# Attention over a batch of 32 graphs in float32: a different order of work before the first batch and after the last

### What is the reference?

```python
q = heads(x @ Wq + bq); k = heads(x @ Wk + bk); v = heads(x @ Wv + bv)   # x: (32, 256, 384), 6 heads of 64
scores = einsum('bhqd,bhkd->bhqk', q, k) / sqrt(64)
probs = softmax(scores + where(adj, 0.0, -9e15))                        # adj: (32, 256, 256)
ctx = einsum('bhqk,bhkd->bhqd', probs, v)                               # heads joined to 384
out = layernorm(x + ctx @ Wf + bf)
```

### What was edited?

The weights of q and k are loaded in six chunks of 128 columns in place of two of 128 and two of 256, and 19 in place of 12 matmuls on zeros run ahead of the first projection. Batch 0's scores of the first two pairs of heads come ahead of v's projection, and those of the third pair between its two halves; batch 0's v goes through other banks of PSUM. VectorE makes batch 0's `qk_lo`, `wv_hi` and `wf_lo`. After slot 30 a written-out end takes the place of the slots: the output product of batch 29 runs as soon as its context is split; batch 31's probabilities are transposed on TensorE, head by head, and copied out of PSUM by ScalarE in place of blocks and DMAs; batch 30's blocks are moved to another buffer, so that they don't wait for the context of batch 29; and the last batch is stored in two halves. The loop's own code is as it was. The diff, cut to its core:

```diff
-WARMING = 12
+WARMING = 19
...
-PARTS = [("q", FIRST), ("k", FIRST), ("q", OTHERS), ("k", OTHERS), ("v", ALL), ("f", ALL)]
...
+PARTS = [(kind, slice(c * P, (c + 1) * P)) for c in range(C) for kind in "qk"]
+PARTS += [("v", slice(0, H)), ("f", slice(0, H))]
+V_PART, F_PART = 2 * C, 2 * C + 1
...
+        moved_late = blocks[1]
+        turned = probsT[:].rearrange("p k i h j b -> p (k i h j b)").rearrange("p (h k j t) -> p h k j t", h=HEADS, k=J, j=J)
+        ident = sb("ident", [P, P])
         ctx_hi = sb("ctx_hi", [P, C, T], F32R)
         ctx_lo = sb("ctx_lo", [P, C, T], F32R)
+        late_hi, late_lo = qk_hi[:, :, 0, :], qk_lo[:, :, 0, :]
...
                 wait(sp, blocks_done, after, apart=True)
-                wait(sp, c_mm[1], n)
+                if isinstance(n, int) and n == B - 2:
+                    to = moved_late
+                    sp.wait_ge(moved[1 - par], moves(n - 1, 1 - par))
+                else:
+                    to = probsT
+                    wait(sp, c_mm[1], n)
                 for i in range(QUADS):
                     for r in range(QUADS):
-                        sp.dma_start(probsT[r * BLOCK:(r + 1) * BLOCK, :, i].rearrange("p k h j b -> p k (h j b)"),
...
             load_w(0)
             load_xT(0, 0)
             load_w(1)
-            sp.dma_start(bcol[:], bias_cols).then_inc(bcol_in, 16)
             load_w(2)
             load_w(3)
             load_w(4)
+            sp.dma_start(bcol[:], bias_cols).then_inc(bcol_in, 16)
+            load_w(5)
+            load_w(V_PART)
+            load_xT(1, 1)
             load_adj(0, 0)
             sp.dma_start(bf_rows[:], bf.to_broadcast((P, H))).then_inc(bf_in, 16)
...
-            load_xT(1, 1)
-            load_w(5)
+            load_w(F_PART)
             load_adj(1, 1)
             load_xT(2, 0)
+            sp.dma_start(ident[:], eye).then_inc(ident_in, 16)
             run(sp, slot)
-            for par in range(2):
-                sp.wait_ge(stored[par], 16 * (B // 2))
+            n = B - 1
+            load_x(n - 1, 1 - n % 2)
+            store(n - 3, 1 - n % 2)
+            load_x(n, n % 2)
+            store(n - 2, n % 2)
+            store(n - 1, 1 - n % 2)
+            for j in range(J):
+                sp.wait_ge(normed[j], B)
+                sp.dma_start(out[n:n + 1].rearrange("b (j p) d -> p (b j) d", p=P)[:, j], y[n % 2][:, j]
+                             ).then_inc(stored[n % 2], 16)
+            sp.wait_ge(stored[0], 16 * (B // 2))
+            sp.wait_ge(stored[1], 16 * (B // 2) + 16)
...
+                to = bank_c[:, j * 512:j * 512 + H] if isinstance(n, int) and n == 0 else bank_s[3 + j][:, 0:H]
+                product3(to,
...
-                    wait(pe, v_done[0], s + 1)
+                    if v_here:
+                        wait(pe, v_done[0], s + 1)
...
-                    wait(pe, v_done[1], s + 1)
+                    if v_here:
+                        wait(pe, v_done[1], s + 1)
...
-                pe.wait_ge(w_hi_done, 1)
-                project("q", 0, 0, gates=[(x_hi_done, 1), (qk_lo_done, 1), (x_lo_done, 1)])
-                pe.wait_ge(qk_lo_done, 2)
+                pe.wait_ge(qk_w_hi_done, 1)
+                project("q", 0, 0, gates=[(x_hi_done, 1), (qk_w_lo_done, 1), (x_lo_done, 1)])
+                pe.wait_ge(qk_w_lo_done, 2)
                 project("k", 0, 0).then_inc(qk_mm[0], 1)
-                pe.wait_ge(qk_lo_done, 3)
-                project("q", 1, 0)
-                pe.wait_ge(qk_lo_done, 4)
-                project("k", 1, 0).then_inc(qk_mm[1], 1)
-                project("q", 2, 0)
-                project("k", 2, 0).then_inc(qk_mm[2], 1)
-                project_v(0, 0, 0, gates=[(w_hi_done, 5), (x_lo_done, 1), (vf_lo_done, 1)])
+                for c in range(1, C):
+                    pe.wait_ge(qk_w_lo_done, 2 * c + 1)
+                    project("q", c, 0)
+                    pe.wait_ge(qk_w_lo_done, 2 * c + 2)
+                    project("k", c, 0).then_inc(qk_mm[c], 1)
+                scores(0, 0)
+                scores(0, 1)
+                project_v(0, 0, 0, gates=[(v_w_hi_done, 1), (x_lo_done, 1), (v_w_lo_done, 1)])
+                scores(0, 2)
                 project_v(0, 1, 0)
...
-                if has(s):
+                if has(s) and (not isinstance(s, int) or s > 0):
...
+            def turn_head(h, to):
+                pe.wait_ge(probs_done[h], B)
+                if h < 4:
+                    pe.wait_ge(masked[to], B)
+                else:
+                    pe.wait_ge(turned_out, h - 3)
+                for kc in range(J):
+                    for j in range(J):
+                        at = (kc * J + j) * P
+                        last = pe.transpose(bank_s[to][:, at:at + P], probs[:, h, j, kc * P:(kc + 1) * P], ident[:])
+                last.then_inc(turned_mm, 1)
+            def late_context(c, to, source, of):
+                for kc in range(J):
+                    for e in range(2):
+                        h = 2 * c + e
+                        last = pe.matmul(to[e * D:(e + 1) * D], of[:, kc, h * D:(h + 1) * D], source(kc, h),
+                                         start=(kc == 0), stop=(kc == J - 1))
+                if c > 0:
+                    last.then_inc(c_mm[c - 1], 1)
+            def end():
+                n = B - 1
+                for c in range(C):
+                    scores(n, c)
+                for part in range(2):
+                    pe.wait_ge(ctx_lo_done[part], n - 1)
+                for j in range(J):
+                    pe.wait_ge(masked[j], B)
+                    late_product(n - 2, j, ctx_hi, ctx_lo)
+                pe.wait_ge(ident_in, 16)
+                for h in range(3):
+                    turn_head(h, 2 + h)
+                pe.wait_ge(moved[1 - n % 2], moves(n - 1, 1 - n % 2))
+                for j in range(J):
+                    pe.wait_ge(v_done[j], n)
+                for c in range(C):
+                    late_context(c, bank_c[:, c * T:(c + 1) * T],
+                                 lambda kc, h: moved_late[:, kc, :, h].rearrange("p i j b -> p j i b"), v[1 - n % 2])
+                for h in range(3, HEADS):
+                    turn_head(h, (5, 2, 3)[h - 3])
+                for j in range(J):
+                    pe.wait_ge(v_done[j], B)
+                for c in range(C):
+                    pe.wait_ge(turned_out, max(2 * c + 2, (3, 3, 4)[c]))
+                    late_context(c, bank_s[4][:, c * T:(c + 1) * T] if c < 2 else bank_s[5][:, 0:T],
+                                 lambda kc, h: turned[:, h, kc].rearrange("p j t -> p (j t)"), v[n % 2])
+                for part in range(2):
+                    pe.wait_ge(ctx_lo_done[part], n)
+                for j in range(J):
+                    pe.wait_ge(y_done[j], n - 1)
+                    late_product(n - 1, j, ctx_hi, ctx_lo)
+                for part in range(2):
+                    pe.wait_ge(ctx_lo_done[part], B)
+                for j in range(J):
+                    pe.wait_ge(turned_out, 5 + j)
+                    late_product(n, j, late_hi, late_lo)
             opening()
             run(pe, slot)
+            end()
...
             def opening():
-                for i in range(5):
-                    high(i)
+                for i in range(2 * C):
+                    high(i, qk_w_hi_done)
                 act.wait_ge(bcol_in, 16)
                 for c in range(C):
                     qk_out(0, c)
                     qk_high(0, c)
-                high(5)
-                for j in range(J):
-                    copy_v(0, j, 0)
                 x_high(1, 1)
+                for h in range(4):
+                    exps(0, h)
+                copy_v(0, 0, 0)
+                exps(0, 4)
+                exps(0, 5)
+                copy_v(0, 1, 0)
+                for c in range(C):
+                    qk_out(1, c)
+                    qk_high(1, c)
+                    if c == 0:
+                        x_high(2, 0)
+                for j in range(J):
+                    copy_v(1, j, 1)
+                high(F_PART, f_w_hi_done)
             def slot(s, par, after):
+                if isinstance(s, int) and s == 0:
+                    return
...
+            def head_out(h, at):
+                act.wait_ge(turned_mm, h + 1)
+                act.wait_ge(c_mm[1], B - 2)
+                act.copy(turned[:, h].rearrange("p k j t -> p (k j t)"), bank_s[at][:]).then_inc(turned_out, 1)
...
+            def end():
+                n = B - 1
+                for part in range(2):
+                    ctx_high(n - 2, part)
+                for h in range(HEADS):
+                    exps(n, h)
+                for h in range(3):
+                    head_out(h, 2 + h)
+                for part in range(2):
+                    ctx_high(n - 1, part)
+                for h in range(3, HEADS):
+                    head_out(h, (5, 2, 3)[h - 3])
+                for part in range(2):
```

(195 more changed lines are left out.)

### Where does the old version spend its time?

How to read it: one execution, slowest core, us unless ns; L and a number is a source line. 1 busy time by engine, 2 the same in 40 slices (tenths; PEclk the granted TensorE clock), 3 DMA queues, 4 the chain that set the end, 5 groups by cost and what they waited for, 6 DMA issues and landing times.

```text
span 618.3 us, 15133 instructions
## 1 busy us (share of the span) xinstructions
PE 589.4 (95%) x4818; PEld 537.1 (87%) x4818; DVE 469.2 (76%) x1576; ACT 403.8 (65%) x1222; POOL 475.1 (77%) x423
## 2 busy tenths in 40 slices
PE   8799999999999999999999999999999999999555
PEld 7789999999898999989899998989999899999543
DVE  3476777787878788787878878887887977778753
ACT  5787666678666667866666786666678666667400
POOL 1898788878788887878888787888978788897521
PEclk9999999999999999999999999999999999999788
DMA  7045556665556566656556655655666565556543
GB/s 251 31 98 148 143 159 158 165 160 153 147 156 157 156 164 161 155 145 156 157 157 163 163 151 146 159 157 156 163 169 148 148 156 154 163 134 155 138 117 102
DMA packets 70295, 93.07 MB, mean 151 GB/s; under 512 B 10496, under 2 KB 66176, under 8 KB 70272
## 3 DMA queue, kind: packets, MB, share of 16 engines
q1 hardware_dynamic: 70272, 92.78, 57.2%
HBM read 29.82 MB, written 12.58 MB: 69 GB/s over the span
## 4 chain that ended last, share of the span: by engine, by line
PE 89%; POOL 4%; SPq 2%; DVE 2%; DMA 1%; issue 1%; ACT 0%; POOLq 0%
PE bank_s L231 63%; PE bank_c L295 15%; PE bank_s L277 11%; SPq L190 2%; DMA wv_raw<-wv_dram 1%; POOL qk_lo L616 1%; POOL probs L604 1%; DVE probs L473 1%; POOL xT_lo L587 1%; POOL wf_lo L593 0%; POOL wv_lo L593 0%; DMA probsT<-blocks 0%; DVE blocks L493 0%; SPq L174 0%; DVE ctx_lo L485 0%
## 5 line engine op out<-in xcount | busy, mean ns | idle before, releaser
L604 POOL TENSOR_TENSOR probs<-probs,inv 128x512 f32<-128x512 f32 x192 | 195.9, 1041 | 93.9 <-DVE inv L480 93.9
L378 ACT ACTIVATE probs<-probs,least 128x256 f32<-128x256 f32 x384 | 190.8, 499 | 14.5 <-DVE least L473 14.4
L473 DVE CUSTOM_DVE_ANT_0 probs<-bank_s,mask 128x256 f32<-128x256 f32 x384 | 140.3, 414 | 38.6 <-PE bank_s L277 38.6
L493 DVE STREAM_TRANSPOSE blocks<-probs 128x512 f32<-128x512 f32 x192 | 133.7, 701 | 36.4 <-POOL probs L604 36.4
L616 POOL TENSOR_TENSOR qk_lo<-qk,qk_hi 128x512 fp32r<-128x512 f32 x96 | 128.6, 1353 | 12.3 <-ACT qk_hi L401 12.2
L414 ACT COPY v<-bank_s 128x384 f32<-128x384 f32 x64 | 27.6, 482 | 154.8 <-PE bank_c L295 151.4
L295 PE MATMUL bank_c<-probsT,v 128*64 128x256 f32 x768 | 92.1, 390 | 5.0 <-DMA probsT<-blocks 5.0
L231 PE MATMUL bank_s<-xT_hi,wq_hi 128*128 128x256 f32 x288 | 84.0, 293 | 4.0 <-POOL xT_lo L587 1.5
L295 PEld LDWEIGHTS bank_c<-probsT,v 128*64 128x64 f32 x768 | 53.3, 139 | 37.4 <-issue 9.6
L231 PE MATMUL bank_s<-xT_hi,wk_hi 128*128 128x256 f32 x288 | 80.8, 281 | 0.0
L231 PE MATMUL bank_s<-xT_lo,wk_hi 128*128 128x256 f32 x288 | 80.7, 280 | 0.0
(11 more groups left out here) (57 smaller groups left out, 1425.7 us busy)
## 6 DMA issues: line engine op xcount, KB each, us to landing
probsT<-blocks SPq DMA_DIRECT2D x512, 96.0 KB, 2.1
xT_raw<-xT_dram SPq DMA_DIRECT2D x32, 384.0 KB, 3.2
resid<-x_dram SPq DMA_DIRECT2D x32, 384.0 KB, 4.6
out_dram<-y SPq DMA_DIRECT2D x32, 384.0 KB, 5.0
adj_in<-adj_dram SPq DMA_DIRECT2D x32, 64.0 KB, 2.8
wv_raw<-wv_dram SPq DMA_DIRECT2D x1, 576.0 KB, 6.8
wf_raw<-wf_dram SPq DMA_DIRECT2D x1, 576.0 KB, 7.8
wq_raw<-wq_dram SPq DMA_DIRECT2D x1, 384.0 KB, 5.3
```

The source lines that it names most:

```text
L378: e = act.activation(probs[:, h, j, :], probs[:, h, j, :], ACT.Exp, bias=least[:, h, j:j + 1], scale=-1.0, accum_out=total[:, h, j:j + 1])
L473: m = dve.tensor_tensor_reduce(probs[:, h, j, :], bank_s[h][:, j * T:(j + 1) * T], mask[par][:, j, :], -SCALE, LEAST_START, ALU.add, ALU.m ...
L493: t = dve.transpose(blocks[par][:, :, :, h].rearrange("p k r j b -> p j (k r) b"), probs[:, h].rearrange("p j (m a) -> p j m a", a=BLOCK))
L604: pool.tensor_tensor(probs[:, h], probs[:, h], inv[:, h, :].unsqueeze(2).to_broadcast((P, J, T)), ALU.mult).then_inc(probs_done[h], 1)
```

### How long did it take before?

| | |
|---|---|
| time, median of 3 runs | 619.98 us (619.88 to 621.79) |
| time of the profiled execution | 620.09 us |
| its span in the trace | 618.3 us |
| TensorE busy | 589.4 us (95%) |
| VectorE, ScalarE, GpSimd busy | 76%, 65%, 77% |
| chain that ended last, by engine | TensorE 89%, GpSimd 4%, DMA queue 2%, VectorE 2% |
| granted TensorE clock | 0.986 on average |

### What was expected?

Between its ends the kernel was taken as bound by TensorE (busy 19.93 of 20 us), so only the ends could gain: 5 us opening plus 11 us end, 16 us, giving 604 us; range 599 to 610 us.

### Faster or slower?

New time over old: 0.9697, so faster.

| | before | after |
|---|---|---|
| time, median | 619.93 us (4 runs, 619.08 to 621.79) | 602.16 us (4 runs, 601.22 to 602.86) |
| profiled execution: time, span | 620.09 us, 618.3 us | 602.86 us, 601.1 us |
| TensorE busy | 589.4 us (95%) | 588.3 us (98%) |
| granted clock, mean | 0.986 | 0.994 |

The ratio is 0.9697 (95% interval 0.9677 to 0.9717): 3.0% or 18.8 us faster. Of the 17.2 us between the two spans, 16.1 us are idle time of TensorE; its busy time falls by 1.1 us, though transposes and matmuls on zeros were added, as less of it runs at a low clock.

What follows compares the result with a forecast made beforehand.

Steps and rivals of the forecast that it cites:

- the opening: Before the loop: TensorE waits of 2.96 and 0.96 us go, smaller weight chunks give an estimated 1 us; about 5 us.
- the end: After the loop: 21.4 us of gains less 10.2 us of added work on the path, about 11 us.
- The move off the path: Last batch: the move between the contexts ending at 590.46 and starting at 603.12 goes, winning 12.7 us.
- the earlier output product: At the end: the first output product starts near 577.5 instead of 582.03 us, winning 4.5 us.
- the clock: At the end: output product and last context, slow before, run at full pace, winning 2 and 2.2 us.
- The transposes: Last batch: 24 transposes added on TensorE at 0.23 us each, costing 5.6 us.
- The tail: At the end: batch 30's output product costs 3.6 us on the path, VectorE's back-to-back layer norms about 1 us.
- a later wait on GpSimd: Possible miss in the opening: a later wait on GpSimd gives its gain back, +4 us.
- The rival that the loop falls into a worse phase: In the loop: earlier start makes TensorE wait 0.7 us in each of 28 batches, 20 us, 624 us; slower: chance 0.02.

### Why was the prediction right, and where its terms were off?

The prediction was 604 us, 5 us from the opening and 11 us from the end. The kernel took 602.16 us, inside the range of 599 to 610. The gain has the cause that was named, idle and slow time of TensorE at the two ends, but it is shared out otherwise: with the changed end alone the kernel was 15.3 us (13.7 to 17.0) faster, with the changed opening alone 3.0 us (1.6 to 4.6). The opening was counted 2 us too high and the end 4 us too low, so that the total came closer than its parts; that is luck.

**The main cause: the last batch's probabilities no longer go through DMAs.** Before, 12.7 us passed from one context's end at 590.46 us to the next one's start at 603.12 us, for 16 DMA issues and the landing of the last, and TensorE filled only 4.9 us of them, with batch 30's output product; now 12 transposes lie there and take 1.46 us together. With blocks and DMAs put back for that batch alone the kernel took 613.63 us, and 11.8 us of the 18.8 us were lost: the wait came back, and with it the low clock behind it (0.50 from 595 to 600 us, a context of 5.39 us instead of 2.8). What is left of the end's gain, 3.5 us (15.3 - 11.8), comes with the rest of the new order, which no run takes apart: the output product of batch 29 starts 4.3 us after the last scores in place of 8.7.

**The move off the path, the earlier output product, the clock: right.** The 12.7 us between the contexts, 4.5 us for the earlier product (4.4 measured), and the 2 and 2.2 us for work that had run at a low clock were all there; the granted clock is 1.00 from the last scores to the last product in the changed kernel, where it was 0.56 to 0.77 in three stretches of it before.

**The transposes: too dear by 2.7 us.** The prediction priced one at half a pair of context matmuls, 0.23 us, 5.6 us for 24. The timeline has 12 in 1.40 us and 12 in 1.46 us, 0.12 us each. Each record lasts 272 ns, but the starts lie 0.11 us apart and the records overlap, so the sum of the records isn't the time on the path. The Trainium skill, TensorE: Matmul & The Clock Gate, section Part 4: PE-mode transpose, gives about 275 ns for one bf16 transpose within a kernel; the records here, of float32, agree with that at 272 ns.

**The tail: too dear by 1.9 us.** Batch 30's output product was charged 3.6 us on the path; it takes 3.3 us, and about 1.0 us of it hides the splitting of the last context, which TensorE used to wait for (608.10 to 609.10 us before), so that it costs 2.3 us. VectorE's second layer norm did cost its 1 us (the last sum starts 1.2 us after its product is ready). The last normalisation and store, with the store now in halves, took 2.9 us instead of 3.4, which the prediction had not counted.

**The opening: 5 us forecast, about 3 us measured.** The step that failed is that two waits of TensorE (2.96 and 0.96 us) would go and nothing would take their place; that a later wait on GpSimd could give the gain back was named only as a possible miss. The first scores did start at 12.8 us instead of 20.9. But in the five traces with the changed opening TensorE still waited 2.3 to 3.6 us in all (waits of 0.2 us or more) from its first projection at 5.3 us to 50 us, where it had waited 5.0 us, so 1.4 to 2.6 us of waits went and not 3.9. In four of the five it also ran at half pace behind one of these waits, which cost 1.7 us (a granted clock of 0.72 over 6 us). The fifth, with ScalarE's order changed, had its last scores 2.8 us ahead of the kernel before, the four others 1.0 to 2.6 us.

One of the new waits is for VectorE. The change put the three subtractions that make batch 0's `qk_lo` on VectorE, two of them beside subtractions on GpSimd. All have both inputs in SBUF, and such subtractions can hold each other up: one that takes 0.69 us alone took 2.9 us beside GpSimd's wv_lo and ended 0.55 us after that did. With GpSimd held back until they were done all took 0.69 us. The Trainium skill, SBUF — State Buffer, section Who interferes with whom, states that a VectorE instruction with two SBUF inputs contends with a GpSimd instruction that reads SBUF, and that the later of the two waits; the trace agrees, with 2.9 against 0.69 us.

Which engine waits then depends on who comes first, and the wait only moves. Without GpSimd in the way the masked scores began 3 us earlier, but v's projection ended later, and the time was the same. With ScalarE's order changed GpSimd got its input 1.8 us earlier, VectorE's wf_lo then stretched from 1.46 to 2.52 us, and the time was the same too. The stretch at half pace lies at another place in each run: from 37.0 to 40.3 us in the changed kernel, from 18.9 to 22.4 us with the opening alone. How much of the spread of the opening's worth (1.6 to 4.6 us) is due to this clock, and how much to the waits, is read from these traces and not shown by a run that takes one of them away.

**The rival that the loop falls into a worse phase: not borne out.** TensorE is busy 20.00 of 20 us in mid-run (19.93 before). From 100 to 500 us it idled 0.7 us in the kernel before and not at all in the five with the changed opening, whose lead grew by 0.5 us or more from batch 2's scores to the last ones. The loop has 24 batches and not the 28 of the prediction, so that its 0.7 us a batch would have been 17 us and not 20.

### What carries over to other kernels?

Where one engine bounds the loop, look for its idle time at the ends, and price a transfer on the last batch's path in full (all its issues plus the landing) against the same step on the idle engine itself: 12.7 us of DMAs against 2.9 us of transposes here. Count with each wait what the clock costs after it. When work is moved to a second engine to run beside a third, check in a trace whether the two hold each other up there: a subtraction that takes 0.69 us alone took 2.9 us here beside one on the other engine.

### What did the hardware show beyond the forecast?

- VectorE and GpSimd can hold each other up on subtractions with both inputs in SBUF, and it was the later one that took longer: a qk_lo of 128x512 on VectorE took 0.69 us alone and 2.9 us behind GpSimd's wv_lo. GpSimd's xT_lo took 2.96 instead of 1.8 us with the opening alone, where VectorE's wf_lo had started 0.2 us before it; with ScalarE's order changed it started first and took 1.84 us, and wf_lo 2.52 instead of 1.46.
- Not every instruction between SBUF and SBUF is so. With the opening alone the first mask, with its single input, took 2.9 us in place of 0.42 us beside wv_lo. But of the 186 block transposes on VectorE in the changed kernel, 155 ran beside an instruction of GpSimd, and none took more than 0.72 us. VectorE's masked scores, read from PSUM, took 0.41 to 0.43 us whether GpSimd was busy or not.
- Float32 transposes of 128x128 start 0.11 us apart, as close as the matmuls of 256 columns in the projections (0.12 us).
- A wait of TensorE of less than 2 us can be followed by half pace, but need not be: 1.60 us before 18.03 us was in the run with the opening alone, 1.79 us before 576.58 us in the changed kernel was not, and neither was 2.96 us before 18.56 us in the kernel before. What decides it stays open.
